# First attention of a four-layer model: selecting each head's rows with masked output weights on TensorE instead of masked steps on VectorE

**Profile.** The page is one execution under the profiler, slowest core; times in us unless marked ns, Lnnn a source line. Parts: engine busy times, 40 slices in busy tenths (PEclk is TensorE's granted clock), DMA queues, the critical chain, the costliest instruction groups (busy, mean ns, idle before and its releaser), DMA issues. The chain is left out here.

```text
span 1844.4 us, 27071 instructions
## 1 busy us (share of the span) xinstructions
PE 1554.3 (84%) x8739; PEld 1002.0 (54%) x8756; DVE 1031.4 (56%) x2126; ACT 1004.5 (54%) x2164; POOL 767.2 (42%) x712
## 2 busy tenths in 40 slices
PE   5658978860877899999789999999989999868898
PEld 3337643330874566666445555555448886323685
DVE  5956675631213655555355555555548886662575
ACT  4324554550423455555556656565538887664686
POOL 1224530027352566666264555545324443022263
PEclk8979977975887999999899999999979999979799
DMA  1008210021223222222211111111027652000330
GB/s 41 1 14 183 62 82 23 1 95 42 80 61 114 45 61 58 58 58 58 70 46 46 36 47 38 44 43 39 24 62 266 228 209 95 1 0 21 123 122 25
DMA packets 62165, 125.50 MB, mean 68 GB/s; under 512 B 14354, under 2 KB 29571, under 8 KB 55532
## 3 DMA queue, kind: packets, MB, share of 16 engines
q1 hardware_dynamic: 59724, 119.57, 22.2%
q0 software_dynamic: 2304, 4.24, 0.7%
HBM read 79.39 MB, written 11.35 MB: 49 GB/s over the span
## 5 line engine op out<-in xcount | busy, mean ns | idle before, releaser
L1852 ACT ACTIVATE h_probs<-psum,h_nmax 128x512 f32<-128x512 f32 (+3 forms) x256 | 132.7, 523 | 132.4 <-DVE h_nmax L1932 77.8
L1932 DVE TENSOR_REDUCE h_nmax<-psum 128x1 f32<-128x512 f32 (+3 forms) x256 | 113.5, 486 | 118.3 <-PE psum L1742 118.3
L1667 POOL TENSOR_TENSOR h_swapped<-h_swapped,rope_tables 128x512 f32<-128x512 f32 x64 | 81.9, 1280 | 158.4 <-DMA h_swapped<-h_raw 158.4
L897 ACT ACTIVATE psum<-psum,f_b 128x512 f32<-128x512 f32 x200 | 131.8, 659 | 27.8 <-PE psum L857 27.8
L823 POOL TENSOR_TENSOR e_lo<-e_gated,e_hi 128x512 fp32r<-128x512 f32 x59 | 76.1, 1290 | 148.1 <-ACT e_hi L909 148.1
L1852 ACT ACTIVATE a_probs<-psum,a_nmax 128x512 f32<-128x512 f32 (+3 forms) x128 | 67.6, 528 | 123.8 <-DVE a_nmax L1932 75.6
L1667 POOL TENSOR_TENSOR a_swapped<-a_swapped,a2f_a_tables 128x512 f32<-128x512 f32 x64 | 82.3, 1286 | 126.1 <-DMA a_swapped<-a_raw 125.9
L932 DVE TENSOR_TENSOR e_lo<-psum,e_hi 128x512 fp32r<-128x512 f32 x168 | 114.7, 683 | 26.4 <-ACT psum L897 26.4
L1739 PE MATMUL psum<-h_k,h_q 64*128 64x384 f32 (+3 forms) x512 | 104.9, 485 | 20.6 <-DVE h_p_t L1941 16.8
L855 PE MATMUL psum<-f_x_hi,f_w_hi 128*128 128x512 f32 x272 | 109.0, 401 | 5.8 <-DVE e_gated L946 3.9
L1749 PE MATMUL psum<-ident,h_probs 128*128 128x128 f32 x640 | 108.7, 277 | 0.4 <-ACT h_probs L1852 0.4
(11 more groups left out here) (471 smaller groups left out, 4074.6 us busy)
## 6 DMA issues: line engine op xcount, KB each, us to landing
e_gate<-gates SPq DMA_DIRECT2D x39, 1024.0 KB, 4.8
a_swapped<-a_raw SPq DMA_DIRECT2D x128, 128.0 KB, 2.3
h_swapped<-h_raw SPq DMA_DIRECT2D x256, 64.0 KB, 2.0
e_gate<-gates SPq DMA_DIRECT2D x16, 512.0 KB, 7.4
f_w<-in_l_experts SPq DMA_DIRECT2D x17, 256.0 KB, 4.9
f_w<-in_l_experts SPq DMA_DIRECT2D x32, 128.0 KB, 4.7
slots<-a_empty SPq DMA_DIRECT2D x1, 2600.0 KB, 7.5
e_got<-slots SPq DMA_DIRECT2D x8, 325.0 KB, 5.5
```

The source lines that it names most:

```text
L897: nc.scalar.activation(to, hidden_bank(n), ex.act_func, **bias(n)).then_inc(act_ready, 1)
L1667: nc.gpsimd.tensor_tensor(swapped[:, j, :], swapped[:, j, :], tables[:, 2 * j + 1, :], ALU.mult).then_inc(sin_ready, 1)
L1852: nc.scalar.activation(probs[:, j % 4, 0:(q + 1) * P], ring[j % RING][:, 0:(q + 1) * P], ACT.Exp, bias=nmax[:, j % 8:j % 8 + 1], accum_out ...
L1932: nc.vector.tensor_reduce(nmax[:, j % 8:j % 8 + 1], ring[j % RING][:, 0:(q + 1) * P], AX.X, ALU.max, negate=True).then_inc(max_ready, 1)
```

**Old kernel.**

| what | value |
| --- | --- |
| time, median of 3 (lowest to highest) | 1852.05 us (1846.07 to 1853.19) |
| the profiled execution: time, span | 1846.22 us, 1844.4 us |
| busy share over the whole span: PE, DVE, ACT, POOL | 84%, 56%, 54%, 42% |
| DVE busy from 52 to 70 us, in the first attention | 17.57 of 18.00 us |
| ACT, PE, POOL busy in the same stretch | 7.15, 13.28, 5.59 us |
| granted TensorE clock, 44 to 57 us; 94 to 100 us; 103 to 106 us | 1.00; 0.64; 0.50 |
| four masked steps (L642, L644): mean of one | 739 and 751 ns |
| ACT copy of 128x512 out of PSUM (L553): mean of one | 600 ns |
| DVE cast of 128x128 (L191): one | 227 ns |

**Reference program.**

```python
B, T, C = (4, 512, 128); H = 16; LS = 32
xg = x.reshape(Bx, ng, LS, Cx)
qkv = jnp.einsum('bglc,cd->bgld', xg, w_qkv)
q, k, v = jnp.split(qkv, 3, axis=-1)
q = rmsnorm(q, ln_w)
k = rmsnorm(k, ln_w)
# q, k, v to (batch, window, head, token, 8)
att = jnp.einsum('bghqd,bghkd->bghqk', q, k) * hd ** -0.5     # causal mask
att = jax.nn.softmax(att, axis=-1)
y = jnp.einsum('bghqk,bghkd->bghqd', att, v)
y = y.transpose(0, 1, 3, 2, 4).reshape(Bx, Tx, Cx)
return jnp.einsum('btc,cd->btd', y, w_proj)
...
x = _layernorm(x + _L0_attn_ref(x, L0_attn_w_qkv, L0_attn_ln_w, L0_attn_w_proj), axis=-1)
```

**Patch.** The four masked steps and `y_fm` go. Instead four copies of `wproj` are made once, each with the rows of all but one head set to zero (`wproj_of`). After the values of a batch, ScalarE copies the four banks of `ps_o` into `o_sb`; in the last batch VectorE copies two of the four. The output is four matmuls that add up in one PSUM bank, each with one masked copy of the weights and that head's columns of `o_sb`. TensorE's first matmul waits for the masked copies too.

```diff
-        y_fm = st.sb("y_fm", [P, W, QT, L])
+        wproj_of = st.sb("wproj_of", [P, HG, P])
+        o_sb = st.sb("o_sb", [P, W, T])
...
-        BACK_STEPS = 2 * G + HG - 1
+        BACK_STEPS = 2 * G
...
                 def out(c):
-                    pe.wait_ge(y_ready, c + 1)
-                    nc.tensor.matmul(ps_o[0], wproj[:], y_fm[:].rearrange("p w t q -> p t w q"), start=True, stop=True).then_inc(out_ready, 1)
+                    pe.wait_ge(y_ready, W * c + W)
+                    of_head = o_sb[:].rearrange("p w (t h q) -> p h t w q", h=HG, q=L)
+                    for h in range(HG):
+                        last = nc.tensor.matmul(ps_o[0], wproj_of[:, h, :], of_head[:, h, :, :, :], start=h == 0, stop=h == HG - 1)
+                    last.then_inc(out_ready, 1)
...
-                pe.wait_ge(mask_ready, 1)
+                pe.wait_ge(mask_ready, 1 + HG)
...
                         copy_v(c + 1)
                         inverse_rms(c + 1)
+                    act.wait_ge(av_ready, c + 1)
+                    if not first:
+                        act.wait_ge(out_ready, c)
+                    for w in range(2 if last else W):
+                        nc.scalar.activation(o_sb[:, w, :], ps_o[w], ACT.Copy).then_inc(y_ready, 1)
...
-                    dve.wait_ge(av_ready, c + 1)
-                    o = core.psum[:, 4:8, :].rearrange("p w (t h q) -> p (w t) h q", h=HG, q=L)
-                    to = y_fm[:].rearrange("p w t q -> p (w t) q")
-                    for h in range(HG):
-                        if h == 0:
-                            step(nc.vector.tensor_scalar(to, o[:, :, h, :], vecs[:, 1:2], None, ALU.mult))
-                        else:
-                            mix = nc.vector.scalar_tensor_tensor(to, o[:, :, h, :], vecs[:, 1 + h:2 + h], to, ALU.mult, ALU.add)
-                            if h < HG - 1:
-                                step(mix)
-                            else:
-                                mix.then_inc(y_ready, 1)
+                    if last:
+                        dve.wait_ge(av_ready, c + 1)
+                        dve.wait_ge(out_ready, c)
+                        for w in range(2, W):
+                            nc.vector.tensor_copy(o_sb[:, w, :], ps_o[w]).then_inc(y_ready, 1)
...
                 nc.vector.tensor_copy(wmaskb[:].rearrange("p (b k) -> p b k", k=L), wmask[:].unsqueeze(1).to_broadcast([P, QT * HG, L])).then_inc(mask_ready, 1)
+                for h in range(HG):
+                    nc.vector.tensor_scalar(wproj_of[:, h, :], wproj[:], vecs[:, 1 + h:2 + h], None, ALU.mult).then_inc(mask_ready, 1)
```

**After the run.** The edit hardly moved the run time (-0.44%).

The changed kernel took 1844.27 us (median of 9 runs, 1837.92 to 1849.61), the kernel before on the same chip 1852.42 us (1846.07 to 1855.02): ratio 0.9956, 95% interval 0.9938 to 0.9973. That is a gain of 8.2 us, 5.0 to 11.5 by the interval. The forecast was 1854 us with a range from 1847. The profiled execution of the changed kernel took 1841.44 us, with a span of 1839.6 us.

A forecast was written before the change was run, and what follows sets the result against it. VectorE was taken to set the first attention's pace, its relief mostly hidden by waits for TensorE's scores. Middle -1.4, start +0.8 and end +2.6 gave +2 us on 1852.05: 1854 us, range 1847 to 1861, no change by the bound.

The forecast's parts named there:

- the sum: Whole kernel: -1.4 us in the middle, +0.8 at the start and +2.6 at the end give +2 us of 1852.05.
- a loss at the start: Before TensorE's first matmul, which waits for the mask: four more 128x128 scalings, about 0.2 us each, delay it by 0.8 us.
- a gain in the middle batches: First attention: VectorE starts at most 0.9 us earlier twice, 0.4 us of it counted as lost, so about -1.4 us.
- a loss at the end: Attention's end: copies save about 1.7 us, four bare matmuls replace one of 2.08 us; net +0.7 to +4.5, taken as +2.6.
- VectorE's relief: First attention: four masked steps removed, about 3.1 us a batch, mostly hidden; at most 0.9 us gained twice.
- upper price: Attention's end: four bare output matmuls take at most 8.3 us, where one took 2.08 us at granted clock 0.50.
- the lower price: Attention's end: four bare output matmuls take at least 4.5 us, where one took 2.08 us.
- the slower outcome: Middle batches: output matmuls at half clock, 8.3 us each, push ScalarE about 5 us past its slack twice; about 1867 us; slower 0.08.

**Why the prediction was wrong.**

**The main cause.** The change gains in two places of the first layer: the norm behind the attention runs at the full TensorE clock, which is 2.2 to 2.4 us, and the batches of the attention run faster because VectorE lost its masked steps, 1.2 and 1.6 us in two traces, and 3.3 us in a third in which a pause of TensorE was missing as well. From the first multiplication by the inverse roots (VectorE's first step on the first batch) to the norm's first output it took 89.20 and 89.41 us in two traces of the kernel before, and 86.05, 86.16 and 83.28 us in three of the changed kernel; the 0.8 us that the change adds ahead of it are not in these. With the three layers behind the first left out, the changed kernel took 240.02 us and the kernel before 244.02 us, so about 4 us (2.1 to 6.6 by the means) of the 8.2 us are shown to lie in the first layer.

**The step that failed: the sum ended where the attention ends.** The forecast of +2 us was a loss at the start, a gain in the middle batches and a loss at the end, and it put nothing for the norm. It priced the added matmuls as a cost and never as something that sets the clock for the work behind them, and the shorter wait ahead of them as time alone. Before, TensorE waited 3.21 us for VectorE, ran one output matmul in 2.08 us at a granted clock of 0.50, and the norm's stretch of 8.44 us had a mean clock of 0.61. After, it waited 1.38 us, ran four matmuls in 3.70 us, and the norm took 6.21 us at 1.00. The three traces of the changed kernel gave 6.21, 6.20 and 6.21 us, the two of the kernel before 8.44 and 8.63. The norm itself is the same code. Two runs without the later layers bracket it. The kernel before with five useless matmuls in TensorE's waits of the last batch had a norm of 7.64 us at 0.78, and took 241.19 us in place of 244.02; the changed kernel with a single output matmul in place of four had 7.68 us at 0.78, and took 240.43 us. The latter has VectorE's relief and the short wait (1.39 us) alone, and its norm was about 1.0 us shorter than before; the three more output matmuls brought the other 1.5. The Trainium skill, in "TensorE: Matmul & The Clock Gate", section "What's actually happening", puts the rule so: "the default state is throttled, and activity releases the throttle." The traces agree, with 0.61 against 1.00 in the same norm.

**The end of the attention was mis-sized.** Forecast: a net of +2.6 us, from four output matmuls between 4.5 us and 8.3 us. That upper price was taken at the clock of the kernel before, which the change itself raises. Four matmuls took 3.70 us, less than the lower price too, since 1.12 us for a lone one seems to hold a start and an end that four in a row share (read from the durations, not tested). From the last batch's first maximum (the start of VectorE's softmax) to the attention's last addition, 19.92 and 19.93 us became 20.60, 20.32 and 19.53: between +0.7 and -0.4 us. The norm and the end together are 4 to 5 us of the 10 us that lie between the forecast and the measured medians.

**Right: most of VectorE's relief became a wait.** The forecast was that VectorE, without the masked steps, would gain at most 0.9 us in each of two batches, 1.4 us in all after losses, and nothing ahead of the last batch, where it already waited 0.92 us. In the first trace of the changed kernel VectorE waited 2.08, 2.75 and 4.05 us for the scores of the second, third and last batch, and the periods between the batches' first maxima fell from 17.51, 18.11 and 19.10 us to 16.65, 17.58 and 18.88: 1.6 us. The same three periods were 1.2 and 3.3 us shorter in the other two traces; in the last, TensorE did not pause in the last batch's scores (1.26 us in the first trace). With a single output matmul and without the later layers they were 1.7 us shorter, so this part does not come from the added matmuls. The 0.92 us, too, stood behind such a pause, of 1.61 us: that nothing is to be gained there held only as long as TensorE paused.

**Right: the start.** From the mask's cast to TensorE's first matmul 0.98 us became 1.76 us: 0.8 us, as forecast, for the four masked copies of the output weights.

**The forecast of the slower outcome did not come.** Output matmuls at half clock between the batches would have delayed ScalarE's inverse roots past the time at which VectorE reads them. The matmuls ran at 1.00, and ScalarE's slack fell only from 1.7 to 1.2 us, where 1.4 of the 1.7 had been forecast to go.

**What stays open.** The whole kernels differed by 8.2 us (5.0 to 11.5) and, when run again, by 6.9 us (3.5 to 10.4), those without the later layers by 4.3 us of their means (2.1 to 6.6). The intervals overlap, so a further gain behind the first layer is neither shown nor excluded. One trace of the whole changed kernel gained 3.0 us there (from 1.84 ahead to 4.8), the other lost 3.8 us (from 3.49 ahead to 0.3 behind), so no lasting place for it was found. Nor does the clock explain all by itself: the whole kernel before with the five useless matmuls, all masked steps left in, had a ratio of 0.9997 (0.9978 to 1.0016); by the means the changed kernel was 5.9 us faster than it (2.3 to 9.5). How much of the whole gain each of the two parts carries alone is not settled; without the later layers the relief with one output matmul gave 3.6 us, the added TensorE work alone 2.8 us, and both together 4.0 us. The two overlap in the norm, and these three figures do not tell them apart, as each has an interval of about 2 us to either side.

**What to carry to other kernels.**

Moving work from a busy engine onto TensorE next to its waits has two prices: the matmuls' own time, at the clock that TensorE will have then, and the clock of whatever stands behind. Look at the granted clock just behind the change, and at what waits for TensorE there; a 2 us gain stood in a norm that the change did not touch. Where a change is worth a few microseconds of a long kernel, cut the kernel behind it before judging the mechanism: with three layers left out, 244.02 and 240.02 us were told apart with five runs of each.

**What the runs showed that had not been expected.**

- Four accumulating 128x512 fp32 output matmuls took 3.70 us at the end of the attention, in each trace of the changed kernel, where the single one of the kernel before took 2.08 us: four times the work in 1.8 times the time, with a granted clock of 1.00 in place of 0.50 as the main difference.
- TensorE paused by 1.26 us within the last batch's scores with no releaser shown, and in seven of the eight traces there was such a pause of 1.3 to 1.9 us, in the one that is left (of the changed kernel) none. There the period of that batch was 17.26 us in place of 18.88. The pause always stands behind the same matmul of the 128, the 121st with four output matmuls and the 127th with one. In each of the seven a 16 KB transfer of the profile's instruction queue (q8) began 0.7 to 1.1 us after the scores, and they went on 1.2 to 1.5 us after its end; in the trace without a pause it had ended 0.3 us before the scores began. This points to instructions that came late, but no run tried it.
